# Keys made ahead of the cross-attention, and the output product moved within TensorE's step

## The edit

Four changes stand in it. The statistics, normalisation, parts and DMA transposes of the first four key tiles are issued in the first layer's steps GROUPS+1 and GROUPS+2, in shared buffers that the first layer has done with; the cross-attention skips those tiles (`fresh`). In TensorE's step the W block now stands between S and PT. ScalarE calls its exponential once in the first layer's last step. The memsets of the normalisation constants are made in the first layer.

```diff
+AHEAD = 4
 # first layer, SP
+            sp.wait_ge(ma["ct"], GROUPS)
+            sp.wait_ge(mb["x2"], 1)
+            for n in range(2):
+                load_keys(sp, s, dram["ctx_1024"], n)
...
+            for n in range(2, 4):
+                sp.wait_ge(s.key["kvn"], 2 * n - 2)
+                load_keys(sp, s, dram["ctx_1024"], n)
+            for v in range(AHEAD):
+                turn_keys(sp, s, v)
 # first layer, GpSimd
+            def key_scale():
...
+                pool.wait_ge(s.key["stats"], AHEAD)
+                pool.tensor_tensor(s.key_rstd[:], s.key_mv[:, :, :, 1], rep(s.norm_mul[:], 1, AHEAD), ALU.mult)
...
+                pool.tensor_tensor(s.key_rstd[:], s.key_rstd[:], s.mhalf[:].rearrange("p (t n) -> p t n", n=2), ALU.pow).then_inc(s.key["rstd"], AHEAD)
+            def key_parts(v):
+                if v == 0:
+                    pool.wait_ge(s.w_norm, 16 * 9)
+                pool.wait_ge(s.key["kvn"], v + 1)
+                pool.tensor_tensor(s.kv[v], s.kv[v], s.ln_g[:], ALU.mult)
...
                 if known(i) and 0 < 2 * i + k <= EXPERTS:
                     split_weights(i, k, 2 * i + k - 1)
+                if known(i) and 2 * i + k == GROUPS + 1:
+                    key_scale()
+                if known(i) and 2 * i + k == GROUPS + 2:
+                    for v in range(2):
+                        key_parts(v)
                 if a := at(i, k, -3):
                     hidden_scale(a[0], a[1])
+                if known(i) and 2 * i + k == GROUPS + 2:
+                    for v in range(2, AHEAD):
+                        key_parts(v)
 # first layer, VectorE
                 if a := at(i, k, -2):
                     invert(a[0], a[1])
+                if known(i) and 2 * i + k == GROUPS + 2:
+                    for v in range(AHEAD):
+                        key_norm(v)
                 if a := at(i, k, -3):
                     hidden(a[0], a[1], at(i, k, 0))
...
                 if a := at(i, k, -4):
                     add_out(a[0], a[1])
                 if known(i) and 2 * i + k == GROUPS + 1:
+                    for v in range(AHEAD):
+                        key_stats(v)
+                    dve.drain()
+                    for v in range(AHEAD):
+                        key_moments(v)
                     dve.wait_ge(b1_t, 1)
 # first layer, ScalarE
                 if end == 3:
                     high_fused(6)
                     high_fused(7)
+                    act.activation(table[:], s.eps[:, 0:1], ACT.Exp)
 # cross-attention, TensorE: the block moves from behind O to here, unchanged
                     last.then_inc(m["s"], 1)
+                if n := number(i, k, AT_W, CHUNKS):
+                    v, r = n
+                    if r % 4 == 0:
+                        wait(pe, m["x3"], 4 * i + (k + AT_W) // 4)
+                        pe.wait_ge(m["o_copied"], v + 3)
+                    if r % 4 == 2:
+                        pe.wait_ge(m["o_copied"], v + 2)
+                    for h in range(4 * (r % 4), 4 * (r % 4) + 4):
+                        last = parts_product(pe, WB[:, 0:P], [part[:, h, :] for part in os_[r // 4 % 2]], [s.vo[:, part, h, :] for part in range(2)],
+                                             h == 0, h == HEADS1 - 1)
+                    last.then_inc(m["w"], 1)
                 if n := number(i, k, AT_PT, CHUNKS):
                     v, r = n
                     pe.wait_ge(m["pn"], v + 1)
```

More of the change, by code:

```diff
@@ L118, with load_keys, turn_keys @@
     pass
+AHEAD = 4
+def load_keys(sp, s, ctx_in, n):
+    cvw = ctx_in.rearrange("(t two) s d -> two t s d", two=2)
+    for half in range(2):
+        rows = slice(64 * half, 64 * half + 64)
+        to = s.key_rows[n % 2]
+        sp.dma_start(to[rows, :, 1 - half, :], cvw[1 - half, 2 * n:2 * n + 2, :, :].rearrange("t s d -> s t d")).then_inc(s.key_loaded[n % 2], 16)
+        sp.dma_start(to[rows, :, half, :], s.xg(n // 2)[rows, 2 * (n % 2):2 * (n % 2) + 2, :]).then_inc(s.key_loaded[n % 2], 16)
+def turn_keys(sp, s, v):
+    sp.wait_ge(s.key["kv"], v + 1)
+    sp.dma_start_transpose(s.kvt[v % 4].rearrange("p (b c) -> p b c", b=4),
+                           s.kvs[v % 4].rearrange("p n b d -> p (n b d)")).then_inc(s.key_turned[v % 4], 16)
 def load_weights(nc, s, dram):
@@ L230, in first_layer @@
         sb = lambda name, shape, dt=F32: ctx.enter_context(nc.sbuf_tensor(name, shape, dt))
-        cs = [sb(f"a_ctx{n}", [P, GT, D]) for n in range(2)]
+        cs = s.ctx_rows
         xn = [sb(f"a_xn{n}", [P, GT, D]) for n in range(2)]
@@ L235, in first_layer @@
         prod = [sb(f"a_prod{n}", [P, NSEQ, P]) for n in range(2)]
-        mix = [sb(f"a_mix{n}", [P, NSEQ, P]) for n in range(2)]
-        ct = sb("a_ctxT", [P, GT * P])
-        vt = sb("a_vT", [P, GT * P])
+        mix = s.mix_keys
+        ct, vt = s.turned
         rows_sb = sb("a_rows", [P, NSEQ, SEQ])
@@ L364, in _ @@
                 sp.dma_start(raw(n).rearrange("p k c -> p (k c)"), dram["L1_xattn_Wkv"][:, 512 * n - 1024:512 * n - 512]).then_inc(raw_k, 16)
+            sp.wait_ge(ma["ct"], GROUPS)
+            sp.wait_ge(mb["x2"], 1)
+            for n in range(2):
+                load_keys(sp, s, dram["ctx_1024"], n)
             sp.wait_ge(s.slots_filled, 16 * len(starts))
             sp.wait_ge(s.w_norm, 16 * 9)
+            sp.wait_ge(ma["vt"], GROUPS)
+            sp.wait_ge(ma["mixed"], GROUPS)
+            for n in range(2, 4):
[3 more added lines that the diff above has]
+                turn_keys(sp, s, v)
         @block.gpsimd
@@ L448, in split_weights @@
                 last.then_inc(w_split, 1)
+            def key_scale():
+                pool.drain()
+                for half in range(2):
+                    rows_of = slice(64 * half, 64 * half + 64)
+                    pool.memset(s.norm_mul[rows_of, half:half + 1], 1.0 + EPS)
+                    pool.memset(s.norm_mul[rows_of, 1 - half:2 - half], 1.0)
+                    pool.memset(s.norm_add[rows_of, half:half + 1], EPS * EPS)
+                    pool.memset(s.norm_add[rows_of, 1 - half:2 - half], EPS)
+                pool.drain()
+                pool.wait_ge(s.key["stats"], AHEAD)
+                pool.tensor_tensor(s.key_rstd[:], s.key_mv[:, :, :, 1], rep(s.norm_mul[:], 1, AHEAD), ALU.mult)
+                pool.drain()
+                pool.tensor_tensor(s.key_rstd[:], s.key_rstd[:], rep(s.norm_add[:], 1, AHEAD), ALU.add)
+                pool.drain()
+                pool.tensor_tensor(s.key_rstd[:], s.key_rstd[:], s.mhalf[:].rearrange("p (t n) -> p t n", n=2), ALU.pow).then_inc(s.key["rstd"], AHEAD)
[4 more added lines that the diff above has]
+                pool.tensor_tensor(s.kv[v], s.kv[v], s.ln_g[:], ALU.mult)
+                pool.drain()
+                pool.tensor_tensor(s.kvs[v][:, 0, :, :], s.kv[v], s.ln_b[:], ALU.add)
+                pool.tensor_tensor(s.kv[v], s.kv[v], s.ln_b[:], ALU.add)
+                pool.drain()
+                pool.tensor_tensor(s.kvs[v][:, 1, :, :], s.kv[v], s.kvs[v][:, 0, :, :], ALU.subtract).then_inc(s.key["kv"], 1)
             def step(i, k):
@@ L597, in store_fused, with key_stats, key_moments, key_norm @@
                 dve.tensor_tensor(rest, FUSED[n % 3][:].rearrange("p (k c) -> p k c", k=4), high, ALU.subtract).then_inc(pr_mc, 1)
+            def key_stats(v):
+                if v % 2 == 0:
+                    dve.wait_ge(s.key_loaded[v // 2], 64)
+                for n in range(2):
+                    dve.bn_stats(s.key_bn[:, v, n, :], s.key_rows[v // 2][:, v % 2, n, :])
+            def key_moments(v):
+                dve.bn_aggr(s.key_mv[:, v, 0, :], s.key_bn[:, v, 0, :])
+                dve.bn_aggr(s.key_mv[:, v, 1, :], s.key_bn[:, v, 1, :]).then_inc(s.key["stats"], 1)
+            def key_norm(v):
+                if v == 0:
+                    dve.wait_ge(s.key["rstd"], AHEAD)
+                    dve.wait_ge(ma["rows"], GROUPS)
+                for n in range(2):
+                    last = dve.tensor_scalar(s.kv[v][:, n, :], s.key_rows[v // 2][:, v % 2, n, :], s.key_mv[:, v, n, 0:1], s.key_rstd[:, v, n:n + 1],
+                                             ALU.subtract, ALU.mult)
+                last.then_inc(s.key["kvn"], 1)
             def step(i, k):
@@ L992, in cross_attention @@
     sem = s.sem
-    c_loaded = [sem(f"c_ctx_loaded{n}") for n in range(2)]
-    kvt_in = [sem(f"c_kvt_in{n}") for n in range(4)]
-    names = ("stats rstd kvn kv g g_high g_copied s max exp rden pn pt pt_high pt_copied o o_high o_copied w x3")
+    c_loaded, kvt_in = s.key_loaded, s.key_turned
+    names = ("g g_high g_copied s max exp rden pn pt pt_high pt_copied o o_high o_copied w x3")
     m = {n: sem("c_" + n) for n in names.split()}
+    m.update(s.key)
     route_names = ("stats rstd xn row_high row_done xt xt_copied logits logits_read exp mask base base_read pos tot")
@@ L1003, in cross_attention @@
         parts = lambda name, shape: [sb(name + part, shape, F16) for part in ("high", "rest")]
```

(50 more changed lines are left out.)

## The program it belongs to

```
x = x + L0_xattn(layernorm(x), ctx, ...)        # first layer: lag correlation per head, top 4 lags
x = x + L0_ffn(layernorm(x), ...)               # quantised feed-forward
x = x + L1_xattn(ctx, layernorm(x), ...)        # the part that the change is about
x = x + L1_ffn(layernorm(x), ...)               # 8 experts, top 2

def L1_xattn(image_embeds, latents, ...):       # 128 sequences, 64 latents + 64 context rows, 128 wide
    x = layer_norm(image_embeds, ln1_g, ln1_b)
    l = layer_norm(latents, ln2_g, ln2_b)
    q = l @ Wq
    kv = concatenate([x, l], axis=1) @ Wkv      # 16 heads of 64
    k, v = split(kv, 2)
    w = softmax((q * scale) @ (k * scale).T)
    return (w @ v) @ Wo
```

## Where the time went without the edit

| | |
|---|---|
| median of 3 runs | 1560.32 us (1559.58 to 1567.14) |
| profiled execution | 1559.63 us, span 1557.8 us |
| granted TensorE clock, mean | 0.957 |
| busy share PE / DVE / ACT / POOL | 87% / 84% / 81% / 70% |
| 700 to 800 us: busy PE / DVE / ACT / POOL | 97.50 / 92.86 / 94.52 / 81.25 us |
| 400 to 410 us: busy PE | 7.20 us |

### Its profile

The page is one execution under the profiler, slowest core; times in us unless marked ns, Lnnn a source line. Parts: engine busy times, 40 slices in busy tenths (PEclk is TensorE's granted clock), DMA queues, the critical chain, the costliest instruction groups (busy, mean ns, idle before and its releaser), DMA issues. The chain is left out here.

```text
span 1557.8 us, 51022 instructions
## 1 busy us (share of the span) xinstructions
PE 1363.0 (87%) x16528; PEld 1150.7 (74%) x16544; DVE 1304.1 (84%) x3902; ACT 1260.8 (81%) x3872; POOL 1089.2 (70%) x1524
## 2 busy tenths in 40 slices
PE   4788899964899999999999999999999929999960
PEld 4677777753788888888888888888887727888850
DVE  3689999884899988999999999999989836777767
ACT  2488888873999999999999999999999917777745
POOL 2478877753666687788878878888887754777760
PEclk9899999986999999999999999999999968999995
DMA  5455544210110111111111111111110003444429
GB/s 157 141 182 205 220 152 164 97 42 18 29 25 20 28 31 32 31 27 32 25 32 29 36 24 32 31 29 29 26 35 21 21 32 77 92 94 85 88 39 324
DMA packets 171727, 110.29 MB, mean 71 GB/s; under 512 B 104952, under 2 KB 152603, under 8 KB 171568
## 3 DMA queue, kind: packets, MB, share of 16 engines
q1 hardware_dynamic: 151968, 86.90, 19.8%
q0 software_dynamic: 8640, 16.93, 3.7%
q10 hardware_dynamic: 10960, 4.46, 1.0%
HBM read 30.09 MB, written 57.16 MB: 56 GB/s over the span
## 5 line engine op out<-in xcount | busy, mean ns | idle before, releaser
L1343 ACT ACTIVATE c_p<-bank,c_nmax 128x128 f32<-128x128 f32 x1024 | 364.6, 387 | 0.8 <-DVE c_nmax L1196 0.7
L1127 POOL TENSOR_TENSOR c_p<-c_p,c_rden 128x512 f32<-128x512 f32 x256 | 266.6, 1041 | 91.4 <-DVE c_rden L1214 85.1
L1343 ACT ACTIVATION_READ_ACCUMULATOR c_p<-bank,c_nmax 128x1 f32 x1024 | 234.0, 229 | 0.0
L1505 POOL DMA_INDIRECT moe_outputs<-e_y,e_to x142 | 162.2, 1142 | 71.7 <-issue 46.4
L112 PE MATMUL bank<-c_kvT,qk_fused 128*128 128x128 f16 x1024 | 186.5, 221 | 14.8 <-DMA c_kvT<-c_kv_parts 14.4
L1196 DVE TENSOR_REDUCE c_nmax<-bank 128x4 f32<-128x512 f32 x256 | 173.4, 677 | 19.7 <-PE bank L114 19.7
L113 PE MATMUL bank<-c_kvT,qk_fused 128*128 128x128 f16 x1024 | 186.6, 221 | 0.0
L114 PE MATMUL bank<-c_kvT,qk_fused 128*128 128x128 f16 x1024 | 186.5, 221 | 0.0
L1393 PE MATMUL bank<-const,c_p 128*128 128x128 f32 x1024 | 156.7, 276 | 22.5 <-DVE c_pT0rest L1225 22.3
L1567 ACT ACTIVATE e_h<-bank,moe_b 128x256 f32<-128x256 f32 x284 | 117.7, 465 | 51.9 <-PE bank L114 46.0
L1172 POOL DMA_INDIRECT moe_slots<-r_rows,r_pos x128 | 131.6, 1028 | 34.3 <-issue 34.0
(11 more groups left out here) (329 smaller groups left out, 5779.6 us busy)
## 6 DMA issues: line engine op xcount, KB each, us to landing
moe_slots<-slot_fill SPq DMA_DIRECT2D x66, 520.0 KB, 5.7
f_z<-moe_outputs SPq DMA_DIRECT2D x32, 256.0 KB, 5.0
x<-in_x SPq DMA_DIRECT2D x16, 256.0 KB, 3.1
a_ctx<-in_ctx SPq DMA_DIRECT2D x32, 128.0 KB, 3.2
moe_stage<-in_L_ffn_W SPq DMA_DIRECT2D x16, 256.0 KB, 3.2
c_rows<-in_ctx SPq DMA_DIRECT2D x64, 64.0 KB, 2.3
c_rows<-x SPq DMA_DIRECT2D x64, 64.0 KB, 2.1
out_x<-x ACTq DMA_DIRECT2D x16, 256.0 KB, 6.8
```

Source lines behind the costliest of these rows:

```text
L1127: pool.tensor_tensor(pr[r % 4][:], pr[r % 4][:], rep(rden[r % 4][:], 2, P), ALU.mult).then_inc(m["pn"], 1)
L1343: last = act.activation(pr[r % 4][:, h, :], SB[r % 2][:, P * h:P * h + P], ACT.Exp, bias=nmax[r % 4][:, h:h + 1], accum_out=den[r % 4][:, ...
L1505: pool.indirect_dma_start(s.z, bass.IndirectOffsetOnAxis(ap=to[t % YBUF][:, h:h + 1], axis=0), ys[t % YBUF][:, h, :], None, bounds_check=2 ...
```

## On the chip

The kernel now needs 3.0% more time.

The changed kernel takes 1606.94 us (median of 9 runs, 1603.93 to 1615.38). The kernel before took 1559.76 us over 10 runs. The ratio is 1.0305, 95% interval 1.0284 to 1.0326: slower by 3.05%. The profiled execution has a span of 1605.2 us.

The account below looks back on a forecast made before the run. TensorE was taken to set the pace in the cross-attention loop (256 steps, some 3.33 us each), VectorE and ScalarE close behind. The sum was 1560.3 + 22 (moved W) - 8 (boundary), about 1573 us, range 1541 to 1600.

Parts of the forecast that it names:

- The direction: Whole kernel: predicted slower, 1573 us; chances 0.58 slower, 0.12 within 0.5%, 0.3 faster.
- the mechanism: Cross-attention loop, TensorE: each tile's first W, moved ahead of the transposes, must wait for VectorE's sum into x.
- the loss per tile: Cross-attention loop: 0.65 us lost at the tile read, estimated 0.3 to 0.4 us each over 64 tiles, 20 to 25 us.
- The discount: Cross-attention loop: the sampled tile's 0.65 us has a slow normalisation, so 0.3 to 0.4 us each was estimated.
- The strongest case for a faster kernel: Loop: VectorE's sum in time in most tiles, W hides most of 21 us of waits; with the boundary about 1540 us.
- The early keys: Boundary: four tiles made earlier remove the 13 us before the first product; after the delay, 5 to 10 us won.
- A delay of 6 to 9 us: First layer's last steps: GpSimd's hidden scale stands behind key statistics made only after 351.2, 6 to 9 us of delay.

## Review

### Why the prediction was wrong

The kernel was forecast at 1573 us, with a range of 1541 to 1600 us, and took 1606.9 us. The direction and the mechanism were right, the size was not, and the range did not hold it.

**The cause of the loss, as forecast.** The output product W of a tile comes in four blocks. The first of them writes the bank that VectorE's sum into x reads, and so waits for it; the sum is the first thing in VectorE's step, behind everything of the step before. With W between scores and transposes, TensorE waited for that sum 53.8 us out of 600, 1.28 us at each tile; before the change it waited 15.2 us in 600 for the low part of the probabilities. With the product moved alone the kernel took 1610.3 us, and with the early keys and only the first block of each tile moved 1601.3 us. With the product still moved, but the sum made one step earlier in VectorE's order, it took 1559.7 us, and with that earlier sum and the product unmoved 1561.8 us; with the early keys and neither, 1555.4 us. So the wait for the sum is the cause of 47 at least of the 51.6 us that the moved product costs, and the later transposes by themselves are left with 4.4 us at most. Open is a smaller loss of another order: with only the first block put back and the other three moved, the kernel took 1571.7 us, 16 us over the early keys alone, with a longer wait before the transposes (23.2 us out of 600 against 14.5). The Trainium skill, "TensorE: Matmul & The Clock Gate", section "Step-by-step: what each phase is for", states that matmuls stay in program order and only weight loads are pulled ahead. The trace agrees: in the changed kernel the last score product was issued at 702.24 us, and the transposes behind the waiting W came only at 704.79, although the low part that they wait for, that of the step before, was begun at 702.58 and over by 703.26.

**The step that failed: the loss per tile.** The prediction compared the ends of one TensorE step in the trace before and got 0.65 us lost for one tile. It then cut this to 0.3 to 0.4 us for the average, 20 to 25 us in all, because the keys' normalisation in that tile was slow. Measured: 0.79 us a tile, 49.9 us between the first and the last sum of the loop (827.6 to 877.6 us). The discount was wrong, and the trace before already shows it. In the tile that was read the two normalisations took 1.15 us, and W began 0.87 us behind the sum (705.06 and 705.93). In the next tile they took 0.60 us, and that distance was the same:

```profile
716.30 0.60 DVE L1203 TENSOR_SCALAR c_kv<-c_rows,c_mv,c_rstd 128x128 f32<-128x128 f32 x2 [0.80 <-POOL c_rstd L1137]
...
718.68 0.28 DVE L1192 TENSOR_TENSOR x<-x,bank 128x128 f32 x1
...
719.55 0.22 PE L112 MATMUL bank<-vo_fused,c_o1high 128*128 128x128 f16 x1
```

From 528 to 1189 us it lies between 0.86 and 0.93 us in all 50 tiles, of which 13 have the slow normalisation. In the changed kernel the tiles with the slow one even waited less: 1.16 to 1.19 us for the sum, against 1.33 us in the mean of the others (500 to 1240 us). One of each kind:

```profile
704.11 0.23 PE L112 MATMUL bank<-vo_fused,c_o1high 128*128 128x128 f16 x1 [1.65 <-DVE x L1264]
...
714.74 1.15 DVE L1275 TENSOR_SCALAR mix_or_keys<-context_rows,c_mv,c_rstd 128x128 f32<-128x128 f32 x2
...
718.00 0.23 PE L112 MATMUL bank<-vo_fused,c_o0high 128*128 128x128 f16 x1 [1.19 <-DVE x L1264]
```

The 0.65 us were not the whole either. W starts 0.33 us behind the start of the sum (703.78 and 704.11), a little sooner than was assumed, and with that the same comparison gives 0.56 us. The comparison left out what comes back, as the two engines wait for each other in a ring: W's 0.67 us now stands between the sum and the transposes, and VectorE, some 93% busy before, sits idle until ScalarE has copied them (26.6 us in 43 waits out of 600). What VectorE loses there it needs for the next tile's sum. That this return path makes the difference up to 0.79 us is argued from these waits, not isolated.

**The gain that was hoped for by the other side.** The strongest case for a faster kernel had the sum in time in most tiles, and W hiding TensorE's wait before the transposes. W did hide that wait, whose idle time fell from 22.5 to 1.4 us over the whole run; but the sum was late in every tile of the steady loop, and the idle time before W rose from 2.5 to 76.8 us.

**The early keys.** 8 us (5 to 10) were forecast. With the product left in its place the kernel took 1555.4 us, 0.33% less (ratio 0.9967, 0.9950 to 0.9984), 4 to 5 us, together with the two small edits on the exponential and the memsets. A delay of 6 to 9 us in the first layer's last steps was forecast. GpSimd's hidden scale did start 5.9 us later (355.69 against 349.76), but the next block started 10.7 us later: a second hidden scale stood behind the parts of two key tiles as well and began 8.9 us later (369.14 against 360.21). The first product of the cross-attention came only 1.9 us earlier and the first sum 3.8 us earlier.

**The sum again with the measured terms.** 1560 + 50 - 5 = 1605 us, against 1606.9 us measured. The 50 us and the 5 us are themselves measured, so this shows only that no third term of size is missing.

### What to carry to other kernels

An item may fill a gap in a step only if everything it waits for is ready at the start of that gap; look up where the releasing instruction stands in its own engine's order, not only how much work fits. When a row of the trace gives the cost of one period, look at the same rows in the neighbouring periods before discounting it. A wait that closes a ring between two nearly full engines is paid in every turn, and what one engine loses in it comes back as lateness of the other. If an accumulator must be drained before it is refilled, put the refill late in its engine's order or the drain early in the other's. Here either took the loss away (1555.4 and 1559.7 us), and both together gained nothing more (1561.8 us).

### What the runs showed of the hardware that was not expected

TensorE was busy only 90.76 us of 100 in the changed kernel (700 to 800 us) instead of 97.50, and its granted clock stayed at the upper level (2.4 GHz) all the same. That held in every stretch from 400 to 1245 us, so there nothing of the loss came from the clock. Behind that the clock fell to the lower level (1.2 GHz) twice, for some 3.4 us each, from about 1247.6 and from about 1288.5 us, soon after TensorE had stood still for 2.67 and 3.12 us for the sum. In the loop of the kernel before, it did not fall. By estimate these 6.8 us at half the clock account for at most 3.4 of the 50 us, half of their length. A stop of 3.01 us that ended at 590.12 us was followed by no fall. The window view of the changed kernel (busy us and count of PE, PEld, DVE, ACT, POOL, then granted clock, DMA share, GB/s):

```profile
590.00:592.00 2.00, 1.88 (x21) 1.52 (x22) 1.32 (x4) 0.56 (x1) 1.39 (x3) 1.00 0.00 0
592.00:594.00 2.00, 2.00 (x38) 2.00 (x36) 1.86 (x6) 1.95 (x11) 1.27 (x2) 1.00 0.00 0
700.00:800.00 100.00, 90.76 (x1241) 79.53 (x1240) 88.49 (x242) 90.11 (x322) 75.95 (x105) 1.00 0.11 27
1249.00:1250.00 1.00, 1.00 (x13) 1.00 (x11) 0.79 (x3) 1.00 (x6) 0.68 (x1) 0.50 0.00 0
1290.00:1291.00 1.00, 1.00 (x5) 0.41 (x3) 0.10 (x1) 0.60 (x1) 0.69 (x2) 0.50 0.00 0
```

One way round the wait would be to give W other columns of its bank by turns. The Trainium skill, "PSUM — Partial Sum Buffer", section "PSUM bank collisions raise a hardware error", says that two engines may not touch one bank in the same 32 partitions at once, even at different columns. By that page the sum would still have to be over before the next W. No run here shows it: none has a second slot for W in its bank, and all eight banks are in use.
